# An attention and expert layer on one core: which products of TensorE stand beside which key tiles

## The edit

Each tile number of a piece gets a parity: the long products (Q, K, V, Wo, U, Y) stand only beside even tiles, and the transposes and small products (h1T, h2T, logits, prefix, xT) only beside odd ones. That holds for all groups of jobs but the last two. The statistics and the normalisation of a block's input rows move from tiles 0 to 3 of the block before it to tiles 28 to 30 of the one before that. The diff, in full:

```diff
--- before.py
+++ after.py
@@ -57,17 +57,22 @@
 ZERO_PARTS = 4
 
 
-PRE_AT = {6: "h1T", 7: "Q", 8: "K", 9: "V"}
-POST_AT = {4: "Wo", 11: "h2T", 14: "logits", 19: "prefix"}
+
+PRE_AT = {5: "h1T", 6: "Q", 8: "K", 10: "V"}
+POST_AT = {4: "Wo", 11: "h2T", 13: "logits", 19: "prefix"}
 PRE_PIECES = ("h1T", "Q", "K", "V")
 LIGHT = ("h1T", "h2T", "logits", "prefix", "xT")
+assert all((t % 2 == 1) == (kind in LIGHT) for at in (PRE_AT, POST_AT) for t, kind in at.items())
 BY_ACT = ("h1T", "Q", "K", "V", "h2T", "xT", "U")
 TABLE_READY = 26
+
+STATS_AT = {0: 1, **{TILES * (n - 2) + 28: n for n in range(2, BLOCKS)}}
 TAIL_BANKS = 3
 TAIL_SETS = 3
 
 
 def job_tiles():
+
 
     at, tile = {}, 0
 
@@ -75,19 +80,26 @@
         i, k = divmod(t, TILES)
         return not (i < BLOCKS - 1 and k in PRE_AT) and not (1 <= i <= BLOCKS and k in POST_AT)
 
-    def take_tile(t):
-        while not is_free(t):
+    def take_tile(t, kind, spread):
+        while not is_free(t) or (spread and (t % 2 == 1) != (kind in LIGHT)):
             t += 1
         return t
 
     for g in range(NG - 1):
         jobs = range(FIRST_JOB[g], FIRST_JOB[g + 1])
         tile = max(tile, TILES * (LAST_BLOCK[g] + 1) + TABLE_READY + 2)
+        spread = g < NG - 2
+        turned = at["xT", jobs[0]] = take_tile(tile, "xT", spread)
+        tile = turned + 1
         for j in jobs:
-            for kind, n in ((("xT", j),) if j == jobs[0] else ()) + (("U", j),) + ((("xT", j + 1),) if j + 1 in jobs else ()) + (("Y", j),):
-                tile = take_tile(tile)
-                at[kind, n] = tile
-                tile += 1
+            at["U", j] = take_tile(max(tile, turned + 1), "U", spread)
+            tile = at["U", j] + 1
+            if j + 1 in jobs:
+                turned = at["xT", j + 1] = take_tile(tile, "xT", spread)
+                if not spread:
+                    tile = turned + 1
+            at["Y", j] = take_tile(tile, "Y", spread)
+            tile = at["Y", j] + 1
 
     jobs = range(FIRST_JOB[NG - 1], FIRST_JOB[NG])
     assert tile <= NT
@@ -990,9 +1002,10 @@
                         copy_chunk(T, ch)
                     if ch == 0 and 1 <= T <= NT:
                         reduce_row(T - 1)
-                    if pre and at == (0, 1):
-                        dve.wait_ge(x_in, 16 * (i + 2))
-                        layer_stats("one", xin, i + 1)
+                    if ch == 1 and T in STATS_AT:
+                        n = STATS_AT[T]
+                        dve.wait_ge(x_in, 16 * (n + 1))
+                        layer_stats("one", xin, n)
                     if ch == 1 and T in PIECES and PIECES[T][0] == "Y":
                         take_y(PIECES[T][1])
                     if post and at == (19, 1):
@@ -1004,9 +1017,9 @@
                     if post and at == (4, 3):
                         wait_taken(dve, "Wo", b)
                         layer_stats("two", x1, b)
-                    if post and at == (14, 0):
+                    if post and at == (13, 1):
                         logits(b)
-                    if post and at == (14, 1):
+                    if post and at == (13, 3):
                         compare(b)
                     if post and at == (16, 1):
                         add_ranks(b)
@@ -1247,10 +1260,11 @@
                     weights(T - 2)
                     if SHARED[(T - 2) % TILES]:
                         add_tile(T - 2)
-                if pre and t == 1:
-                    inverse_deviation("one", i + 1)
-                if pre and t == 3:
-                    normalise("one", xin, xin, rows_of_batch(c1a_r, i + 1), rows_of_batch(sa_r, i + 1), i + 1)
+                if T - 1 in STATS_AT:
+                    inverse_deviation("one", STATS_AT[T - 1])
+                if T - 2 in STATS_AT:
+                    n = STATS_AT[T - 2]
+                    normalise("one", xin, xin, rows_of_batch(c1a_r, n), rows_of_batch(sa_r, n), n)
                 if post and t == 2:
                     bias_residual(b)
                 if post and t == 6:
```

## What the kernel has to compute

```python
h = _layernorm(x) * (1 + ca) + sa
Q, K, V = h @ Wq + bq, h @ Wk + bk, h @ Wv + bv       # 2 x 4096 x 256
Q, K, V = (m.reshape(N, 16, 4096, 16) for m in (Q, K, V))
A = softmax(einsum('neax,nebx->neab', Q * s, K * s), axis=2)   # over the queries
Out = einsum('neab,neax->neax', A, V).reshape(N, 4096, 256)    # V weighted by the row sums of A
x = x + ga * (Out @ Wo + bo)
h = _layernorm(x) * (1 + cb) + sb
top2 = top_k(h @ Wg + bg, 2)                            # 8 experts
eo = relu(h @ W1[e] + b1[e]) @ W2[e] + b2[e]            # for the two chosen experts
x = x + gb * (gamma * layernorm(h + mixed) + beta)
```

## Where the time went without the edit

| what | before |
|---|---|
| median of three runs | 5778.49 us |
| the profiled execution's own time | 5775.78 us |
| its span | 5774.0 us |
| VectorE (DVE) busy | 5068.6 us (88%) |
| TensorE (PE) busy | 5047.1 us (87%) |
| ScalarE (ACT) busy | 4288.5 us (74%) |
| GpSimd (POOL) busy | 3549.2 us (61%) |
| TensorE granted clock, mean | 0.961 |

### One profiled run, no edit

The page is one execution under the profiler, slowest core; times in us unless marked ns, Lnnn a source line. Parts: engine busy times, 40 slices in busy tenths (PEclk is TensorE's granted clock), DMA queues, the critical chain, the costliest instruction groups (busy, mean ns, idle before and its releaser), DMA issues.

```text
span 5774.0 us, 91809 instructions
## 1 busy us (share of the span) xinstructions
PE 5047.1 (87%) x31496; PEld 1913.2 (33%) x31496; DVE 5068.6 (88%) x10206; ACT 4288.5 (74%) x3386; POOL 3549.2 (61%) x4831
## 2 busy tenths in 40 slices
PE   3888889998899998999899998899889998899954
PEld 1222223442233322333233432343323342233434
DVE  3999999998999999988998989898898899988931
ACT  2888877877777777777777777787777787777831
POOL 1566665656765567555775567665686566765543
PEclk7999999999999999999999999999999999999988
DMA  4343224433344413444324432434334432344236
GB/s 111 93 112 72 32 30 93 91 88 66 77 96 88 102 44 81 104 92 89 54 79 91 106 77 49 95 92 88 73 63 103 90 92 59 81 94 90 84 119 196
DMA packets 500531, 495.98 MB, mean 86 GB/s; under 512 B 38112, under 2 KB 411232, under 8 KB 500064
## 3 DMA queue, kind: packets, MB, share of 16 engines
q1 hardware_dynamic: 487776, 456.54, 35.7%
q0 software_dynamic: 12288, 33.57, 1.8%
HBM read 363.09 MB, written 126.89 MB: 85 GB/s over the span
## 4 chain that ended last, share of the span: by engine, by line
PE 37%; DVE 22%; POOL 15%; issue 13%; DMA 6%; SPq 4%; ACT 3%; POOLq 0%; DVEq 0%; ACTq 0%
DVE E L818 19%; PE R L684 14%; PE S L673 13%; POOL pool_sum L1057 4%; DMA xs<-sorted_dram 4%; PE M L647 3%; PE M L636 2%; SPq L428 2%; ACT E L740 2%; POOL E L1055 2%; PE M L596 2%; POOL rz L1037 2%; POOL yg L1170 1%; POOL x L1096 1%; DMA E<-sorted_dram 1%
## 5 line engine op out<-in xcount | busy, mean ns | idle before, releaser
L818 DVE TENSOR_SCALAR_CACHE_REDUCE E<-S 128x1024 f32<-128x1024 f32 x4096 | 4823.5, 1218 | 448.9 <-PE S L673 432.2
L740 ACT ACTIVATE E<-E,row_min 128x4096 f32<-128x4096 f32 x1024 | 3801.4, 3714 | 626.4 <-DVE row_min L825 626.1
L673 PE MATMUL S<-qT,kT 128*128 128x512 bf16 x8192 | 2416.0, 386 | 274.4 <-DVE E L818 230.8
L684 PE MATMUL R<-E,wsum 128*32 128x512 f32 (+1 forms) x16384 | 2011.3, 565 | 88.6 <-POOL wsum L1041 88.6
L1037 POOL TENSOR_TENSOR rz<-zsum,minus_one 128x1 f32<-128x1 f32 x1024 | 566.3, 553 | 1649.9 <-ACT E L740 1642.9
L673 PEld LDWEIGHTS S<-qT,kT 128*128 128x128 bf16 x8192 | 588.1, 98 | 2243.7 <-DVE E L818 1648.8
L1057 POOL TENSOR_TENSOR pool_sum<-pool_sum,E 128x1024 f32<-128x1024 f32 x448 | 1070.5, 2390 | 37.4
L684 PEld LDWEIGHTS R<-E,wsum 128*32 128x32 f32 x16384 | 328.4, 109 | 989.4 <-issue 801.3
L1055 POOL TENSOR_SCALAR E<-E,rz 128x1024 f32<-128x1024 f32 x448 | 500.8, 1118 | 1.0 <-issue 0.6
L759 ACT ACTIVATE hid<-M,bias_s 128x128 f32<-128x128 f32 x644 | 183.3, 367 | 249.0 <-PE M L636 249.0
L636 PEld LDWEIGHTS M<-xT,w1s 128*128 128x128 f32 x2576 | 337.3, 191 | 47.3 <-ACT hT L746 3.8
(11 more groups left out here) (205 smaller groups left out, 2572.9 us busy)
## 6 DMA issues: line engine op xcount, KB each, us to landing
w1s<-in_L_ffn_W SPq DMA_DIRECT2D x161, 512.0 KB, 3.8
w2s<-in_L_ffn_W SPq DMA_DIRECT2D x161, 512.0 KB, 4.0
sorted_dram<-hid SPq DMA_DIRECT2D x12, 2816.0 KB, 17.9
qT<-q_dram SPq DMA_DIRECT2D x256, 128.0 KB, 9.4
kT<-k_dram SPq DMA_DIRECT2D x256, 128.0 KB, 10.2
E<-in_L_ffn_W SPq DMA_DIRECT2D x46, 512.0 KB, 4.6
bias_s<-bias_dram SPq DMA_DIRECT2D x161, 130.0 KB, 3.6
xs<-sorted_dram SPq DMA_DIRECT2D x161, 128.0 KB, 2.8
```

The lines of the kernel that those rows point to most:

```text
L673: last = pe.matmul(S[n % 3][:, h, :], kT[b % 2][:, tile_cols(tile)], qT[b % 2][:, q0:q0 + 512], start=True, stop=True)
L684: last = pe.matmul(R[32 * q:32 * q + 32, h, :], wsum[T % 3][:, DH * (1 - e):DH * (3 - e)], heads[:, q, e, h, :], start=(tile == 0 and e == ...
L740: nc.scalar.activation(E[T % RING][:, :], E[T % RING][:, :], ACT.Exp, bias=row_min[T % 3][:, :], scale=-1.0, accum_out=zsum[T % 3][:, :]). ...
L818: dve.tensor_scalar(E[T % RING][:, ch * CHUNK:(ch + 1) * CHUNK].rearrange("p (h n) -> p h n", h=2), S[n % 3][:, :, :], -1.0, None, ALU.mul ...
```

## Expected

VectorE's chunk copies set the pace, waiting 432.2 us for TensorE's scores. Stops for xs add 240 us, spreading and moved normalisation win about 70 us: sum +170 us, so 5950 us, range 5875 to 6015 us.

## On the chip

Run time went up by 3.8%.

| what | before | after |
|---|---|---|
| median of the runs | 5780.09 us (4 runs) | 6003.89 us (4 runs, 5995.66 to 6007.17) |
| ratio, with its 95% interval | | 1.0385 [1.0367, 1.0403] |
| span of the profiled execution | 5774.0 us | 5993.9 us |
| granted TensorE clock, mean | 0.961 | 0.944 |

The change makes the kernel 3.9% slower. The first view is that of the costliest groups of the page of after: operation, count, then busy time, mean of one in ns, and the idle time just before it with what ended most of it.

The account below looks back on a forecast made before the run.

Parts of the forecast that it names:

- the order of SyncE's DMA queue: TensorE's 187.8 us of waiting for xs, 21 waits up to 10.9 us, comes from queue order, not from crowded products.
- the transpose stops for about 17 us: TensorE at xT in tile 15: wants xs near 2515.5 us, landing near 2532.5, so the stop grows to about 17 us.
- Such a stop comes in 24 blocks: First six groups: 24 x 17 = 408 us, plus about 20 us for the unspread group, against 187.8 us before.
- Even spreading and the moved normalisation: VectorE's other waits: even spreading and normalisation moved from a block's busy start should win about 70 us.
- under 190 us: VectorE's 432.2 us wait, less some 52 start and 188 or more stops: left for crowded products and GpSimd's late weights.
- The strongest way to the other side: Loads drain early, tile 15 stop about 7 us, balanced tiles win 80 us or more: about 5700 us; chance of faster 0.11.

## Review

### Why the direction and the mechanism were right, and what was mis-sized

The main cause of the slowdown: the change puts the transpose of a job's rows (the tile xs) two tiles earlier behind the same burst of 16 loads of the next block's Q and K, and in all four blocks of a group instead of three. TensorE's wait for these rows grew from 187.8 to 436.2 us, VectorE's wait for scores from 432.2 to 650.0 us, and the time from 5780.09 to 6003.89 us. With 4 of the 16 loads issued instead of all, the kernel before took 5546.24 us and the changed one 5556.21 us, so 214 of the 224 us hang on the burst. With the changed kernel's transpose moved from tile 15 to tile 17 alone, it took 5793.52 us.

Step by step, as the forecast had it:

- TensorE's wait for a job's rows comes from the order of SyncE's DMA queue, where they stand behind the 16 loads of Q and K, and not from tiles crowded with long products. Right. With the rows issued ahead of the burst, the changed kernel fell to 5750.45 us and the wait for the rows was gone.
- In the changed kernel the rows land 22.9 us after the first Q load, and the transpose stops for about 17 us. Right: in the stop looked at the product started 22.9 us after that load (2224.86 to 2247.73), and TensorE had stood for 16.94 us.
- Such a stop comes in 24 blocks, with about 20 us more in the group that keeps the old order: 240 us more than now. Right: 26 waits, 436.2 us, 248.4 us more.
- Even spreading and the moved normalisation win about 70 us of VectorE's other waits. This is the term that was mis-sized: the stops grew by 248 us and the time by 224, so about 25 us came back, not 70, which is most of the 54 us by which the forecast was too low (5950 against 6003.89). Even these 25 are not all balance. In that stop TensorE stood 16.94 us and VectorE waited only 15.7; in one of the kernel before it was 10.77 and 10.2. From these two stops, 24 of the long ones against 21 of the short ones hide some 17 us more, an estimate. With only 4 of the 16 loads issued, VectorE waits 213.0 us for scores in the kernel before and 210.2 us with the change: a gain of 3 us. The trace of before could have warned of it. From 2548 to 2688 us, between two stops, VectorE waits for scores only in small bits (us in total, times, longest):

```profile
DVE E L818 <- PE S L673: 3.9, 11, 0.5
```

These are tiles filled with jobs as densely as the old order has them, so the crowding that the change evens out cost little there. The forecast took all that was left of the total wait, under 190 us (192 by its own terms), as open to the change, and did not look at which tiles it lay in.
- A cost that the forecast did not have at all: the comparison of expert scores on VectorE went from 11.6 to 44.3 us in total, 33 us more, because the change moved it from the second chunk of tile 14 to the last of tile 13 (the last section shows why that costs). The changed kernel with a quarter of the loads has it too (43.9 us), as it has 40.0 us of short waits for the rows, and it is there 10 us slower than the kernel before with the same cut. How these 10 us are made up, of the comparison's 33, the short waits and some gain of the spread, was not tried.
- The strongest way to the other side was that the loads drain early, the stop in tile 15 stays at about 7 us and the time is about 5700 us. It did not happen; with the transpose in tile 17 the stops were 8.2 us, and even then the kernel took 5793.52 us.

With the rows issued first both kernels kept waits: in the changed one 132.4 us for the up weights (24 times) and 23.6 us for the down weights (twice), in the kernel before 121.9 us for the down weights (20 times), at 5750.45 and 5730.20 us. Moving one load out of the burst's way hands the stop to the next.

### What to carry to other kernels

Before pieces of work are moved for the balance of an engine, write beside each piece what it loads and where that load stands in its issuing engine's program: here two tiles (10.8 us) less between a load behind a burst and its use, in four blocks of a group instead of three, cost 224 us, and with the burst cut down balance took 3 us off VectorE's waits. Where a total wait is to be won back, look in which stretches it lies first; the whole-span total says nothing of whether it is of the kind that the change can reach. And when a stop goes to the next transfer after its own was moved, look at the burst itself: with a quarter of its loads, and so with part of the input left out, both kernels came to about 5550 us. A smaller burst that keeps the result, or one issued in parts, was not tried.

### What the runs showed of the hardware that was not expected

A VectorE operation of 0.29 us took 1.67 us, with no idle time before it and no wait that the profile names. In the changed kernel the comparison of the expert scores, which reads the same small SBUF tile twice, is here between copies (timeline of VectorE of after):

```profile
2224.75 1.67 DVE L865 TENSOR_TENSOR gt<-lg 128x128 f32<-128x128 f32 x1
2226.35 0.28 DVE L866 TENSOR_TENSOR eq<-lg 128x128 f32<-128x128 f32 x1
```

and GpSimd at the same time (its timeline of after):

```profile
2223.91 2.37 POOL L1070 TENSOR_TENSOR pool_sum<-pool_sum,E 128x1024 f32<-128x1024 f32 x1
```

GpSimd's sum ends at 2226.28 us and the comparison at 2226.42; the comparison for equality (eq) behind it, of the same shape, takes 0.28 us. The durations of the first comparison over the span (minimum, median, maximum in ns, then first and last start), of the changed kernel:

```profile
L865 DVE TENSOR_TENSOR gt<-lg x32: 285/1680/2051, 331.4 to 5771.7; 128x128 f32<-128x128 f32 x32
```

and of the kernel before, which makes it one chunk after GpSimd's sum has ended in the block looked at (2338.69 to 2341.06 against 2342.23 us):

```profile
L853 DVE TENSOR_TENSOR gt<-lg x32: 284/286/1096, 335.4 to 5551.1; 128x128 f32<-128x128 f32 x32
```

The copy of scores ahead of it, which reads PSUM and writes SBUF, overlaps the sum without a delay of either: it took its usual 1.22 us (2223.61 to 2224.83), and the sum, which began in the middle of it, its usual 2.37 us. The Trainium skill, "SBUF — State Buffer", section "SBUF: two separate sides", says that a VectorE operation with two SBUF inputs and a GpSimd operation that reads SBUF exclude each other for the whole instruction, the one that starts first going first. The trace agrees: the comparison ends 0.14 us after the sum. So it does in the whole trace of the changed kernel: 25 of the 32 comparisons start while such a sum is under way, and each ends 0.15 us after it; the other 7 take 0.29 us. With the jobs packed as before and the rest of the change kept, it is mostly the comparison for equality that starts beside the sum: 17 of 32 do, take 2.45 to 2.48 us and end 0.15 to 0.16 us after it.

The other finding is the rate of the burst of Q and K loads. The 16 loads of Q and K carry 2 MB and are through only after about 22 us, at 102 to 106 GB/s in the three stretches of 5 us from 2230 to 2245 us in the trace of after, while the busy share of the DMA engines is given as 1.25 and 1.26. The rate of all transfers of after from 2236 to 2249 us, in 40 slices of 0.33 us, shows the end of the burst:

```profile
GB/s 98 147 113 90 96 80 99 95 98 142 120 85 91 91 93 95 142 129 98 90 102 104 104 88 98 151 118 91 99 91 95 91 145 271 378 397 362 356 189 6
```

As soon as xs, the up weights and their bias are what is left, the same engines move 356 to 397 GB/s. So a load of 128 KB whose median is 2.8 us is held up not by its size but by the slow transfers ahead of it. The program shows two ways in which they differ from those behind: each Q or K load fills only 16 partitions, and in pieces of 512 bytes. Which of the two makes them slow was not tried.
